# Layer 0 of a graph network projected in three column groups, with one product that turns, adds and centres

**Trace summary.** One profiled execution on the slowest core, in us unless ns is written; L12 is line 12 of the kernel. 1 busy time (PEld: TensorE's weight loads), 2 busy tenths in 40 slices (PEclk: granted clock), 3 DMA queues, 4 the chain that ended last, 5 costly groups with the idle time before them and its releaser, 6 DMA issues.

```text
span 4585.1 us, 106735 instructions
## 1 busy us (share of the span) xinstructions
PE 3547.1 (77%) x41254; PEld 3028.1 (66%) x41254; DVE 2643.6 (58%) x3863; ACT 1086.1 (24%) x2563; POOL 2308.6 (50%) x2427
## 2 busy tenths in 40 slices
PE   3788888888888888886677777777777777777777
PEld 2677777777777777776566666666666666666666
DVE  5455555555555555555455556665556565655565
ACT  1111111111111111113233333333333333333333
POOL 5555555555555555553444444554445445445542
PEclk9899988888888989887788888888888888888887
DMA  3111111111111111111122222222222222222221
GB/s 103 21 22 20 20 21 20 20 20 21 21 20 20 21 21 20 20 21 54 36 37 37 39 41 37 38 41 38 38 37 40 39 38 41 38 37 37 41 38 36
DMA packets 216602, 150.08 MB, mean 33 GB/s; under 512 B 121048, under 2 KB 197255, under 8 KB 216073
## 3 DMA queue, kind: packets, MB, share of 16 engines
q0 software_dynamic: 77504, 39.84, 9.1%
q1 hardware_dynamic: 137992, 100.77, 8.8%
q10 hardware_dynamic: 576, 2.40, 0.1%
HBM read 134.57 MB, written 8.22 MB: 31 GB/s over the span
## 4 chain that ended last, share of the span: by engine, by line
PE 37%; issue 14%; another core or an unknown queue 1%; DVE 1%; ACT 1%; ACTq 0%; DVEq 0%
PE ps L636 20%; PE ps L717 7%; PE ps L649 5%; PE ps L675 2%; PE ps L699 1%; PE ps L687 1%; ACT p_left L846 0%; PE ps L599 0%; DVE room L1095 0%; DVE room L1010 0%; DVE p_left L1006 0%; ACT p_left L886 0%; DVE row_var L969 0%; DVE xg L1038 0%
## 5 line engine op out<-in xcount | busy, mean ns | idle before, releaser
L564 POOL DMA_INDIRECT xg<-h_table,idx x2422 | 2297.8, 949 | 2217.3 <-PE ps L717 1472.1
L636 PE MATMUL ps<-h,blocks 128*128 128x448 f32 x9856 | 2306.9, 391 | 44.4 <-DVE blocks L1024 34.4
L636 PEld LDWEIGHTS ps<-h,blocks 128*128 128x128 f32 x9856 | 1957.5, 203 | 262.2 <-issue 69.1
L1024 DVE TENSOR_TENSOR blocks<-scratch,ps 128x896 fp32r<-128x896 int16 x704 | 761.3, 1082 | 896.5 <-remote 875.1
L717 PE MATMUL ps<-room,xg 128*32 128x39 f32 (+2 forms) x21882 | 665.4, 259 | 289.5 <-issue 284.5
L717 PEld LDWEIGHTS ps<-room,xg 128*32 128x32 f32 x21882 | 547.9, 142 | 413.1 <-issue 397.3
L1033 DVE SCALAR_TENSOR_TENSOR scratch<-ramp_sb,scratch,ps 128x448 f32<-128x448 f32 x704 | 476.6, 677 | 552.0 <-remote 272.8
L649 PE MATMUL ps<-att_tab,p_left 128*128 128x49 bf16 x4689 | 260.2, 198 | 554.5 <-issue 552.3
L1095 DVE TENSOR_TENSOR room<-coef,ps 128x702 f32<-128x702 f32 (+1 forms) x522 | 606.7, 1204 | 4.9 <-DVE ps L1044 0.2
L649 PEld LDWEIGHTS ps<-att_tab,p_left 128*128 128x128 bf16 x4689 | 198.7, 105 | 610.7 <-issue 609.8
L1038 DVE TENSOR_REDUCE xg<-scratch 128x32 f32<-128x448 f32 x704 | 436.7, 620 | 25.7
(11 more groups left out here) (108 smaller groups left out, 1122.3 us busy)
## 6 DMA issues: line engine op xcount, KB each, us to landing
xg<-h_table,idx POOLq DMA_INDIRECT x2422
rows_b<-typ_short SPq DMA_DIRECT2D x130, 258.0 KB
scratch<-q_short SPq DMA_DIRECT2D x260, 96.0 KB
rows_b<-dst_short SPq DMA_DIRECT2D x130, 126.0 KB
coef<-in_edge_dram SPq DMA_DIRECT2D x130, 54.0 KB
att_tab<-p_table SPq DMA_DIRECT2D x393, 8.1 KB
p_table<-room SPq DMA_DIRECT2D x8, 297.0 KB
X<-in_x_dram SPq DMA_DIRECT2D x7, 224.0 KB, 4.4
```

Source lines behind the costliest of these rows:

```text
L564: pool.indirect_dma_start(xg[:, g.q, t - g.s * J, :], None, h_table[n], bass.IndirectOffsetOnAxis(ap=idx[:, t:t + 1], axis=0)).then_inc(L. ...
L636: last = pe.matmul(found_ps[b], blocks[:, b, c, :], h_2[:, a, c], start=(c == 0 and a == 0), stop=(c == NCH - 1 and a == 1))
L1024: dve.tensor_tensor(blocks[:, b], q_b[:, g.b, i, :].unsqueeze(1).broadcast_to([P, NCH, P]), block_ps.unsqueeze(2).broadcast_to([P, NCH, P] ...
```

**Old kernel.**

- time, median of 3 runs: 3137.06 us (3133.96 to 3137.2)
- span of the profiled execution: 4585.1 us
- PE busy: 3547.1 us (77% of the span), 41254 matmuls
- VectorE, GpSimd, ScalarE busy: 58%, 50%, 24%
- layer 0, 250 to 2000 us: PE busy: 1490.72 of 1750 us, granted clock 0.89
- PE idle there, until released by its own issue, before L717: 249.5 us
- PE idle there, released by VectorE, before L636: 8.7 us
- layer 1, 2300 to 4500 us: PE busy: 1640.67 of 2200 us, granted clock 0.83

**Task.**

```python
h = jnp.maximum(_layernorm(x, axis=-1), 0.0)
x = x + _L0_gnn_ref(h, edge_index, edge_weight1, edge_attr_3, edge_attr_5, L0_gnn_W)
h = jnp.maximum(_layernorm(x, axis=-1), 0.0)
x = x + _L1_gnn_ref(h, ..., src, dst, edge_type_86)

# _L0_gnn_ref, for each edge e and each (le, ln, lo) of six combinations:
    base = jnp.einsum('ijk,ei,emj->emk', CG[le, ln, lo], sh[le], feats[ln])
    msg[lo] = msg[lo] + jnp.einsum('io,eik->eok', W[idx], base)
# then summed over the edges of each target node
```

**Patch.** Layer 0 uses the two functions that only layer 1 used. `project` (formerly `project_in_quarters`) multiplies each of the three chunks of weights (96x32, now the stationary operand) with `G` (156 columns, both halves), each chunk into a column group of its own; ScalarE copies the 96x156 result to SBUF; `sum_quarters` then multiplies it with `units`: 32 columns of stacked unit matrices, which add the three parts, and 32 columns of the same less 1/32, which add and centre them. This second product stands behind the search for the group's other tiles and just ahead of the edge sums. The centred half of the weights is no longer made.

```diff
@@ sb
-        four_units = sb("four_units", [P, F])
+        units = sb("units", [P, 2 * F])
+        four_units = units[:, 0:F]
-        w0c = sb("w0c", [P, CQ[0], 2 * F])
-        w0_sum = sb("w0_sum", [P, CQ[0]])
+        w0c = sb("w0c", [P, CQ[0], F])
@@ tensor, edge_sums
-                    wait(pe, L.o_set, g.order() - 1)
-                    wait(pe, L.added, g.order() - 1)
-                    for h in range(hh):
-                        for c in range(cq):
-                            rows = NQ[n] * F
-                            last = pe.matmul(o_ps[0:w, h, 0:no], G_sb[0:rows, c, h, 0:w], weights[0:rows, c, :],
-                                             start=(c == 0), stop=(c == cq - 1))
-                    last.then_inc(L.turned, 1)
-
-                def project_in_quarters(g):
-
-                    hh, w = g.halves()
-
-                    pe.wait_ge(L.G_set, g.order())
                     wait(pe, L.oT_set, g.order() - 1)
                     wait(pe, L.added, g.order() - 1)
                     for c in range(cq):
-                        rows, q = (P, c) if c < MQ else (F, 0)
+                        rows, q = (NQ[n] * F, c) if c < MQ else (F, 0)
                         last = pe.matmul(oT_ps[q * F:(q + 1) * F, 0:hh * w], weights[0:rows, c, :], G_sb[0:rows, c, 0:hh, 0:w],
-                                         start=(c < MQ), stop=(c > 0), tile_position=(0, q * F))
+                                         start=(c < MQ), stop=(c > 0 or cq <= MQ), tile_position=(0, q * F))
                     last.then_inc(L.projected, 1)
...
                     pe.nop().then_inc(L.turn_go, 1)
                     for h in range(hh):
-                        last = pe.matmul(o_ps[0:w, h, 0:no], oT_sb[:, h, 0:w], four_units[:], start=True, stop=True)
+                        rows = NQ[n] * F
+                        last = pe.matmul(o_ps[0:w, h, 0:no], oT_sb[0:rows, h, 0:w], units[0:rows, 0:no], start=True, stop=True)
                     last.then_inc(L.turned, 1)
...
                     find_rows(tiles[0:1])
-                    if n == 0 and gs[2]:
+                    if gs[2]:
                         project(gs[2])
-                    if n == 1 and gs[2]:
-                        project_in_quarters(gs[2])
                     find_rows(tiles[1:])
-                    if n == 1 and gs[2]:
+                    if gs[2]:
                         sum_quarters(gs[2])
@@ scalar
-                    act.activation(oT_sb[:, 0:hh, 0:w], oT_ps[:, 0:hh * w].rearrange("p (h w) -> p h w", h=hh),
+                    rows = NQ[n] * F
+                    act.activation(oT_sb[0:rows, 0:hh, 0:w], oT_ps[0:rows, 0:hh * w].rearrange("p (h w) -> p h w", h=hh),
                                    ACT.Copy).then_inc(L.oT_set, 1)
...
-                    if n == 1 and gs[2]:
+                    if gs[2]:
                         copy_oT(gs[2])
@@ vector, once
-            dve.tensor_tensor(four_units[:], two_units[:, 0:F], two_units[:, F:2 * F], ALU.add).then_inc(units_set, 1)
+            dve.tensor_tensor(four_units, two_units[:, 0:F], two_units[:, F:2 * F], ALU.add).then_inc(units_set, 1)
+            dve.wait_ge(units_set, 2)
+            dve.tensor_scalar(units[:, F:2 * F], four_units, -1.0 / F, None, ALU.add).then_inc(units_set, 1)
...
-            dve.tensor_tensor(w0c[:, :, 0:F], w0_sb[:], cg_sb[:], ALU.mult).then_inc(w0_set, 1)
-            dve.wait_ge(w0_set, 1)
-            dve.tensor_reduce(w0_sum[:], w0c[:, :, 0:F], AX_X, ALU.add).then_inc(w0_set, 1)
-            dve.wait_ge(w0_set, 2)
-            dve.scalar_tensor_tensor(out=w0c[:, :, F:2 * F], in0=w0_sum[:].unsqueeze(2).broadcast_to([P, CQ[0], F]),
-                                     scalar=-1.0 / F, in1=w0c[:, :, 0:F], op0=ALU.mult, op1=ALU.add).then_inc(w0_set, 1)
+            dve.tensor_tensor(w0c[:], w0_sb[:], cg_sb[:], ALU.mult).then_inc(w0_set, 1)
```

More of the change, by code:

```diff
@@ L761, in _ @@
             last.then_inc(q_turned, 1)
-            pe.wait_ge(w0_set, 3)
+            pe.wait_ge(w0_set, 1)
             pe.wait_ge(pw_set, 1 + MQ)
@@ L765, in _ @@
             pe.wait_ge(split_set, NCH)
-            pe.wait_ge(units_set, 2)
+            pe.wait_ge(units_set, 3)
             edge_sums(0)
```

**Forecast.** TensorE was taken to bound layer 0. The products would save 8 to 17 us, the second hand-over cost at most 0.05 us in most groups: net about 8 us less, 3129 us, range 3108 to 3154.

**Outcome.** The edit cost 0.72% of the run time.

The changed kernel takes 3157.58 us (median; 3155.38 to 3159.51) against 3135.79 us before: ratio 1.0072, 95% interval 1.006 to 1.0083. It is slower by 22 us, 0.17 us for each of the 131 groups of layer 0.

The account below looks back on a forecast made before the run.

Parts of the forecast that it names:

- the size of the cover: Layer 0, ahead of the placing: 0.6 us of edge sums just hide the 0.27 us copy of o, costing at most 0.05 us.
- 0.06 to 0.13 us less per group: Layer 0's products on TensorE: 0.67 to 0.74 us stand where 0.80 stood, 8 to 17 us less in all.
- the rest of the stream: TensorE's other work in layer 0: given no change of its own; only the products and the two hand-overs were weighed.
- TensorE sets the pace: Layer 0: TensorE, busy 1490.7 of 1750 us, is the bound; changes to its stream count in full, 131 times.
- The first hand-over: Layer 0, product to copy to turning product: hides behind one or two tiles' search (14 matmuls, 2.94 us each).
- The way named as the strongest to the other side: Layer 0, before the placing: drain, copy and semaphores take 0.9 us, 0.3 uncovered; 39 us less 15, 3161 us; slower had 0.27.

**Why the prediction was wrong.**

The forecast was 8 us faster, 3129 us, with a range up to 3154 us. The kernel became 22 us slower, just outside it.

**What decided it: a wait for the copy of o, and a slower pace in the search.** TensorE's step in layer 0 grew by 0.175 us, 22.9 us over 131 groups. Three terms make it up. The wait of the placing for ScalarE's copy of `o` adds 0.08 us (11 us). The search matmuls, which the change does not touch, run at the slower of two paces in far more groups, which adds some 0.11 us (15 us). The products and their edges save some 0.02 us (under 3 us). With the placing moved behind eight tiles of edge sums and nothing else changed, the kernel took 1.0012 of before in place of 1.0072, so some 18 of the 22 us hang on where the placing stands. The wait is shown by runs; why the pace changed is not.

**The step that failed: the size of the cover.** Before, six products stood ahead of the search for the group's other tiles, and 5.85 us of search hid ScalarE's copy. Now the product that makes `o` stands behind that search, and the placing follows after four tiles of edge sums. The prediction saw this and counted "24 matmuls at 26 ns or 0.6 us" of cover, so that the copy would just fit, at a cost of 0.05 us at most. The 26 ns came from 48 edge-sum matmuls in 1.26 us, in a profiled execution of 4585.1 us with a granted clock of 0.851. In a profile as fast as the timed runs the 24 take 0.415 us, 17 ns each, and the row of 48 reads 0.77 us. From the start of the turning product to the start of the placing there are 0.359 + 0.525 = 0.884 us; the stream alone fills 0.359 + 0.415 = 0.774 us. The difference of 0.11 us is waited for, and 0.03 us of it comes back as the placing itself is shorter (0.552 against 0.581 us). 0.081 us and 131 groups are 11 us.

The changed kernel with a second copy of `o` ahead of the first took 1.0128 of before; with the same second copy and the placing behind eight tiles it took 1.0014. That is the sign of a wait which is open in one order and closed in the other, and the search is alike in both traces. The kernel before, with its product moved behind the search, has the same 0.081 us at the placing (its time stayed at 1.0005 of before, as the search in one piece made up for it).

The Trainium skill says, in Perfetto Trace Analysis under Tensor Engine Instruction, that the end of a matmul in a profile is an estimate made from its size and a delay. The traces agree: for this wait the timeline of the changed kernel prints nothing, and its groups show 4.5 us of idle time ahead of the placing over 113 steps, 0.04 us each, where the starts give 0.11 us.

**The second step that failed: "0.06 to 0.13 us less per group" for the products.** The durations were taken from layer 1 and the old product, and the saving was 0.043 us (0.396 + 0.359 against 0.798). The turning product took 0.359 us where 0.27 us was forecast, the one in column groups 0.396 us where 0.40 to 0.47 us was. The sum left out that going from the whole array to column groups has a price. TensorE's weight loads show it, in the kernel before (the profile of 3135.9 us) and then in the changed one:

```profile
807.80 2.73 PEld L636 LDWEIGHTS ps<-h,blocks 128*128 128x128 f32 x14
810.54 1.05 PEld L662 LDWEIGHTS ps<-w0c,p_left 96*78 96x78 f32 x12
811.51 5.58 PEld L636 LDWEIGHTS ps<-h,blocks 128*128 128x128 f32 x28
817.39 0.37 PEld L717 LDWEIGHTS ps<-room,xg 128*32 128x32 f32 x24 [0.30 <-issue]
```

```profile
806.75 2.77 PEld L636 LDWEIGHTS ps<-h,blocks 128*128 128x128 f32 x14
809.84 0.15 PEld L661 LDWEIGHTS ps<-p_left,w0c 96*32 96x32 f32 x6 [0.31 <-issue]
810.23 5.67 PEld L636 LDWEIGHTS ps<-h,blocks 128*128 128x128 f32 x28 [0.24 <-issue]
815.92 0.49 PEld L674 LDWEIGHTS ps<-units,p_left 96*78 96x78 f32 x4
```

Where the old product followed the search, the weight loads ran on without a gap. The new one has 0.31 us without a load ahead of it and 0.24 us behind it; the old kernel had the 0.30 us only once, at the edge sums. In starts, the last search matmul ahead of column groups holds the stream for 0.29 to 0.30 us and ahead of the old product or the turning product for 0.20 us, so one such entry costs 0.09 us. The old kernel has one behind its search, at the edge sums. The changed one has one at its first product and one, within the 0.359 us of the turning product, at the edge sums. At equal pace, 203 ns, search and products take 3.03 + 0.396 + 5.78 + 0.359 = 9.57 us against 2.94 + 0.798 + 5.85 = 9.59 us: 0.02 us saved, not 0.06 to 0.13. The Trainium skill says, in TensorEngine Tiling (Array Packing) under Key Properties, that a change of the tiling mode drains TensorE; the two gaps agree with it. No run changed the tiling of the product alone, so this is read from the trace and not shown by an experiment.

**The term put at nothing: the rest of the stream.** The prediction took it that TensorE's other work stays as long as it was. The search did not: the share of its tiles at 207 ns in place of 203 ns rose (of the stretches with 28 matmuls from 0 of 115 to 108 of 114, 0.10 us each). This is the largest term of the loss. The granted clock is 1.00 in this stretch in both profiles, so it isn't the cause.

**What held.** TensorE sets the pace, and what is added to its stream counts for each group: 0.175 us in the trace and 131 groups are 22.9 us. Downwards this would not have held for long: GpSimd's nine gathers take 11.25 us of a step of 11.31 us, so that by an estimate from these two no more than 0.06 us per group, 8 us, could have been gained. The first hand-over, product to copy to turning product, is hidden: the copy runs inside 5.88 us of search. The way named as the strongest to the other side, a wait of 0.3 us per group for the copy after the turning product, which would give 3161 us, came in kind but not in size: it is 0.11 us, as the turning product's own 0.359 us covers a part of the 0.9 us. That the time came out near 3161 us is luck; the missing saving and the slower search filled the difference.

**What stays open.** What sets the pace of the search. With the placing late the slower pace is left in 4 of 114 first tiles and 66 of 115 of the others, and 0.074 us per step came back (3.072 + 5.877 to 3.038 + 5.837 us), far from the copy. With the second copy, where the wait is still open and longer, it is 4 of 113 and 58 of 113 (3.039 and 5.836 us). So this part doesn't grow with the wait; it moves with the order and the timing of the steps, in ways that these runs don't separate. It is also what is left with the placing late, 4 us by the timed runs and 0.02 us per step in the trace.

**What to carry to other kernels.**

When a product is split in two with a copy between them, look at the copy behind the second one as well: the hand-over that was already there may lose the work that hid it. Size a cover by start-to-start distances from a profile whose span matches the timed runs; in one that is 46% longer than a timed run, the row of 48 small matmuls read 1.26 us in place of 0.77 us. If the cover is short by 0.1 us, moving the consumer a few instructions later costs nothing: here it took 0.6 of the 0.72% back, half of it at the wait. And compare the stretches that the change does not touch as well: here the largest part of the loss stood in one of them.

**What was not expected of the hardware.**

A search in one piece is worth less than its own rows tell. In the kernel before, its 14 and 28 matmuls with a product between them take 2.965 + 5.850 us, and with the product moved behind them the 42 take 8.625 us, 0.19 us less. But the product, now ahead of column groups, takes 0.919 us in place of 0.798 us, and 0.07 us is left.

The same matmuls (128x448, float32, granted clock 1.00) have two paces, some 203 and some 207 ns from start to start, and a tile mostly keeps one.

Two copies of 78x128 on ScalarE in a row start 0.18 us apart, though each is recorded with 0.27 us.
